# Issuing the output stores from GpSimd's queue in a window-attention kernel

## The chip, the cores and the metric

One core of a Trainium2 chip runs the kernel. The metric is the device time of one execution in microseconds (us), the median of several runs. PE is TensorE, DVE is VectorE, ACT is ScalarE, POOL is GpSimd and SP is SyncE, which here only issues DMAs. An engine's name with a q (SPq, POOLq) is its queue.

## The reference: what is computed

The input x has the shape (32, 16, 16, 96): 32 images of 256 positions with 96 channels, in float32. The output is x plus an attention layer of its group norm:

```
g   = group_norm(x, 32 groups of 3 channels, per image)
qkv = g @ Wqkv + bqkv                          (96 -> 288)
for each window of 16 consecutive positions and each of 3 heads of width 32:
    a = softmax(q k^T / sqrt(32) + bias)       (16 x 16, bias from a table of relative positions)
    o = a v
out = x + concat(o) @ Wm + bm
```

## The kernel before, in words

The work is cut into 16 chunks of 512 positions (two images). A chunk is laid out as 4 blocks of 128 positions: a tile of 128 partitions by 4 x 96 numbers, 192 KB. A chunk passes through five stages in five successive steps of a software pipeline, and there are 20 steps. In step s the engines work on chunk s (transposes of x, statistics for the group norm), chunk s-1 (normalisation `xn_t`, products for q, k and v), chunk s-2 (scores, softmax's maximum and exponential), chunk s-3 (product with v, division by the sum) and chunk s-4 (output product, residual sum, store). In the code `st.n(-4)` and the like are the counts that a semaphore reaches when the chunk so far back is done, and `st.has(-4)` says whether there is such a chunk.

The order of the work on each engine is written out by hand: each engine has a `step` function that issues its instructions in a fixed order, and semaphores tie the engines together. An engine goes through its queue strictly in order, so an instruction that waits holds all behind it.

- SP (lines 260 to 311): in step s it issues the load of chunk s+1 into one of four slots of `x_in` (line 266, waits for `x_kept`, which says that POOL has copied the slot's old content), then four copies of v into a block-diagonal tile (line 283, waits for ACT's `v_copied`), then the store of chunk s-4 out of one of four slots of `y_out` (line 274, waits for `y_ready`, POOL's residual sum). For the last chunk the sum is made by DVE (line 587) and the store waits for `y_tail`. At the end SP waits for all stores (line 311).
- POOL (lines 314 to 407): in step s it first makes the residual sum of chunk s-4 (line 363, after ACT's copy of y, line 435). Then come five small operations for chunk s that turn group statistics into `rstd` and `shift` (lines 374, 376, 379, 383, 385; the first waits for DVE's `group_copied`, line 619, and the last raises `norm_ready`). Then it copies x of chunk s-2 into `y_out` (line 405), which raises `x_kept`. For this copy it waits until the slot's earlier store has landed (line 398).
- ACT (lines 437 to 496): in step s it copies parts of k (line 445), normalises chunk s-1 as `xn_t` (line 458, waits for `norm_ready`), copies y of chunk s-4 out of PSUM (line 435), copies v (line 478), takes the exponential (line 484), and copies k and q (lines 426, 495, 496).
- PE: transposes of x (line 734, wait for the load), output product (line 763), scores (line 783), the second head's k (line 795, waits for `xn_t`), the product with v (line 817), group statistics (line 832), q (line 852), v (line 864).
- DVE: statistics, softmax's maximum and subtraction (lines 595, 602), group sums (line 619), division (line 639), transposes (lines 545 to 547, 651, 660).

After step 15 there is no chunk left to normalise, so the residual sums of the last chunks have no small operations behind them.

Of the kernel before, what the change touches and what calls it, by code (L numbers as in the profile page):

```python
# [38 lines left out]
X_SLOTS = 4  # L39
Y_SLOTS = 4  # L40


def build_preact_window_attention(nc, x, w_qkv, b_qkv, w_m, b_m, rel_table, out):
# [11 lines left out]
    NB = TOK // P  # L55
    PPB = P // PAIR
    PAIRS = TOK // PAIR
    CHUNKS = BATCH * IMG // TOK
# [5 lines left out]
    out_dram = out.rearrange("i h w c -> (i h w c)").rearrange("(n b p c) -> n p b c", b=NB, p=P, c=C)  # L64

    with ExitStack() as ctx:
        def sb(name, shape):
            return ctx.enter_context(nc.sbuf_tensor(name, shape, F32))
# [4 lines left out]
        def sem(name):  # L73
            return ctx.enter_context(nc.semaphore(name))
# [37 lines left out]
        y_out = sb("y_out", [P, Y_SLOTS, NB * C])  # L112
# [24 lines left out]
        rel_loaded = sem("rel_loaded")  # L137
        x_head_loaded = sem("x_head_loaded")
        x_loaded = [sem(f"x_loaded{i}") for i in range(X_SLOTS)]
        y_stored = [sem(f"y_stored{i}") for i in range(Y_SLOTS)]  # L140
        pool_consts = sem("pool_consts")
        pool_filled = sem("pool_filled")
# [45 lines left out]
        y_ready = sem("y_ready")  # L188
        y_tail = sem("y_tail")
# [70 lines left out]
        @block.sync  # L260
        def _(sp):
            def load(st, d):
                slot = (st.s + d) % X_SLOTS
                if st.after(d - X_SLOTS):
                    sp.wait_ge(x_kept, st.n(d - X_SLOTS))
                sp.dma_start(x_in[:, slot, :].rearrange("p (b c) -> p b c", b=NB), x_dram[st.chunk(d)]).then_inc(x_loaded[slot], 16)

            def store(st, d):
                slot = (st.s + d) % Y_SLOTS
                if st.added_in_place(d):  # L270
                    sp.wait_ge(y_tail, 2)
                else:
                    sp.wait_ge(y_ready, st.n(d))
                sp.dma_start(out_dram[st.chunk(d)], y_out[:, slot, :].rearrange("p (b c) -> p b c", b=NB)).then_inc(y_stored[slot], 16)

            def spread_v(st, d):
                par = (st.s + d) % 2
                sp.wait_ge(v_copied, st.n(d))
                if st.after(d - 2):
                    sp.wait_ge(pv_done, st.n(d - 2))  # L280
                for j in range(PPB):
                    rows = slice(j * PAIR, (j + 1) * PAIR)
                    sp.dma_start(v_bd[rows, par, j, :, :, :].rearrange("k b h e -> k (b h e)"),
                                 v_sb[rows, par, :, :, :].rearrange("k b h e -> k (b h e)")).then_inc(v_spread[par], 16)

            first = x_in[:, 0, :].rearrange("p (b c) -> p b c", b=NB)
            sp.dma_start(first[:, 0:NB // 2, :], x_dram[0][:, 0:NB // 2, :]).then_inc(x_head_loaded, 16)
            sp.dma_start(first[:, NB // 2:NB, :], x_dram[0][:, NB // 2:NB, :]).then_inc(x_loaded[0], 16)
            sp.dma_start(w_qkv_sb[0:C, :], w_qkv).then_inc(weights_loaded, 16)
            sp.dma_start(rel_sb[:, :], rel_table).then_inc(rel_loaded, 16)  # L290
            load(Step(1), 0)
            sp.wait_ge(dve_consts, 4)
            sp.dma_start(w_qkv_sb[C:C + 1, :], b_qkv.rearrange("(a n) -> a n", a=1)).then_inc(weights_loaded, 16)
            sp.dma_start(w_m_sb[0:C, :], w_m).then_inc(weights_loaded, 16)
            sp.dma_start(w_m_sb[C:C + 1, :], b_m.rearrange("(a n) -> a n", a=1)).then_inc(weights_loaded, 16)
            for c in range(2, X_SLOTS):
                load(Step(c), 0)
            sp.wait_ge(act_zeroed, 3)
            sp.wait_ge(dve_consts, 6)
            for s in range(2, STEPS):  # L300
                st = Step(s)
                if X_SLOTS <= s + 1 < CHUNKS:
                    load(st, 1)
                if st.at(3):
                    sp.wait_ge(pool_zeroed, 2)
                if st.has(-2) and not st.x_stays(-2):
                    spread_v(st, -2)
                if st.has(-X_SLOTS):
                    store(st, -X_SLOTS)
            for slot in range(Y_SLOTS):  # L310
                sp.wait_ge(y_stored[slot], 16 * (CHUNKS // Y_SLOTS))

        @block.gpsimd
        def _(pool):
# [35 lines left out]
            def add_residual(st):  # L350
                if st.has(-4) and not st.added_in_place(-4):
                    slot = (st.s - 4) % Y_SLOTS

                    if st.x_stays(-4):
                        residual_x = x_in[:, (st.s - 4) % X_SLOTS, :]
                        pool.wait_ge(x_loaded[(st.s - 4) % X_SLOTS], st.uses(-4, X_SLOTS))
                        pool.wait_ge(y_stored[slot], st.uses(-8, Y_SLOTS))
                    else:
                        residual_x = y_out[:, slot, :]
                        pool.wait_ge(x_kept, st.n(-4))  # L360
                    pool.wait_ge(y_copied, st.n(-4))
                    pool.sem_inc(pool_waited, 1)
                    nc.gpsimd.tensor_tensor(y_out[:, slot, :], y_sb[:, st.s % 2, :], residual_x, ALU.add).then_inc(y_ready, 1)  # L363

            def step(st):
                add_residual(st)
                if st.has(0) and not st.at(0):
                    par = st.s % 2
# [551 lines left out]
```

## Time and profile before

| what | value |
|---|---|
| median of 2 runs | 106.45 us (106.25 to 106.65) |
| the profiled execution | 106.93 us |
| its span, first to last instruction | 105.2 us |
| mean granted TensorE clock | 0.992 |

All rows below come from that one profiled execution. Its span is 105.2 us; the other 1.7 us lie around the span. Durations taken from rows are therefore to be compared with 106.93 us, and the runs without a profile lie 0.3 to 0.7 us below that. Starts are in us from the span's start.

### The profile page before, as it was taken

The page shows a single profiled execution, that of the slowest core. Times are in us where ns is not written, and L with a number is a line of the kernel's source. Part 1 is how long each engine was busy: PE and PEld are TensorE (multiplying, and loading weights), DVE is VectorE, ACT ScalarE, POOL GpSimd, SP SyncE. Part 2 cuts the span into 40 slices and gives each one's busy share as a digit, 9 for nine tenths or more (in the row PEclk, how much of TensorE's full clock was granted, in tenths as well). Part 3 has the DMA queues.
Part 4 walks back from the last instruction along what each step waited for, and adds up shares of the span by engine and source line. Part 5 has one row for each costly group of instructions (what it writes and reads, how often), then busy time and mean ns, then how long its engine had stood idle before and what let it go on. Part 6 is the DMA issues. An engine that isn't in the chain of part 4 may idle for free.

```text
span 105.2 us, 3921 instructions
## 1 busy us (share of the span) xinstructions
PE 95.8 (91%) x1436; PEld 77.9 (74%) x1436; DVE 90.9 (86%) x265; ACT 81.9 (78%) x169; POOL 53.3 (51%) x124
## 2 busy tenths in 40 slices
PE   5988896999999999999999999999999999998850
PEld 5686445797888888887978878879698887777650
DVE  5748699899989999999899899999899999989950
ACT  6976769597969797888979797979787979999210
POOL 6922897164637364637372736555464637400330
PEclk9999999999999999999999999999999999999996
DMA  1650012324442735362625444442753422320025
GB/s 50 156 150 0 0 26 58 101 54 94 115 109 65 164 81 130 88 159 46 152 61 136 118 119 107 118 99 48 180 132 87 103 56 58 94 81 0 3 75 150
DMA packets 19903, 9.53 MB, mean 91 GB/s; under 512 B 17995, under 2 KB 19884, under 8 KB 19884
## 3 DMA queue, kind: packets, MB, share of 16 engines
q1 hardware_dynamic: 19884, 9.29, 35.1%
q8 instruction: 11, 0.18, 0.8%
q14 instruction: 8, 0.07, 0.2%
HBM read 3.30 MB, written 3.15 MB: 61 GB/s over the span
## 4 chain that ended last, share of the span: by engine, by line
PE 42%; DVE 11%; DMA 8%; issue 6%; ACT 5%; POOL 2%; POOLq 1%; DVEq 0%; ACTq 0%
PE ps_y L763 9%; DMA x_in<-in_x_dram 8%; PE ps_s L783 7%; PE ps_q L852 6%; PE ps_ok L817 6%; PE ps_v L864 5%; PE ps_x L734 4%; PE ps_ok L795 3%; DVE o_t L660 2%; ACT v_bd L473 2%; DVE shifted L602 2%; DVE row_max L595 2%; DVE chan_parts L571 1%; DVE k_bd L547 1%; POOL y_out L405 1%
## 5 line engine op out<-in xcount | busy, mean ns | idle before, releaser
L363 POOL TENSOR_TENSOR y_out<-y_sb,y_out 128x384 f32<-128x384 f32 x14 | 14.0, 1001 | 25.2 <-ACT y_sb L435 19.0
L864 PEld LDWEIGHTS ps_v<-w_qkv_sb,xn_t 128*128 128x128 f32 x128 | 16.7, 191 | 7.2 <-issue 7.2
L864 PE MATMUL ps_v<-w_qkv_sb,xn_t 128*128 128x128 f32 x128 | 17.0, 276 | 0.0
L484 ACT ACTIVATE expd<-shifted 128x384 f32<-128x384 f32 (+1 forms) x17 | 8.5, 503 | 10.9 <-DVE shifted L602 9.9
L852 PE MATMUL ps_q<-xn_t,w_qkv_sb 128*128 128x512 f32 x30 | 16.9, 644 | 0.0
L795 PE MATMUL ps_ok<-xn_t,w_qkv_sb 128*32 128x512 f32 x32 | 16.7, 604 | 0.0
L458 ACT ACTIVATE xn_t<-ps_x,shift,rstd 96x256 f32<-96x256 f32 x31 | 15.8, 556 | 1.2 <-DVE shift L632 0.6
L817 PE MATMUL ps_ok<-v_bd,exp_t 128*32 128x132 f32 x360 | 16.6, 277 | 0.0
L763 PE MATMUL ps_y<-w_m_sb,o_t 128*128 128x96 f32 x120 | 16.3, 279 | 0.2 <-DVE o_t L660 0.2
L783 PE MATMUL ps_s<-k_bd,q_t 128*32 128x96 f32 x496 | 13.6, 248 | 2.7 <-ACT k_bd L445 1.4
L763 PEld LDWEIGHTS ps_y<-w_m_sb,o_t 128*128 128x128 f32 x120 | 14.5, 191 | 1.4 <-DVE o_t L660 0.8
L783 PEld LDWEIGHTS ps_s<-k_bd,q_t 128*32 128x32 f32 x496 | 10.5, 109 | 5.0 <-issue 4.9
L817 PEld LDWEIGHTS ps_ok<-v_bd,exp_t 128*32 128x32 f32 x360 | 12.8, 108 | 0.5 <-DMA v_bd<-v_sb 0.3
L571 DVE BATCH_NORM_STATS2 chan_parts<-ps_x 96x6 f32<-96x256 f32 x31 | 11.8, 419 | 1.1 <-PE ps_x L734 0.6
L383 POOL TENSOR_TENSOR rstd<-var_eps,mhalf_t 96x2 f32<-96x2 f32 x15 | 10.7, 714 | 2.3 <-POOL var_eps L379 2.1
L660 DVE STREAM_TRANSPOSE o_t<-o_n 96x512 f32<-96x512 f32 (+1 forms) x17 | 10.8, 639 | 0.0
L639 DVE TENSOR_TENSOR o_n<-ps_ok,o_rcp 96x512 f32<-96x512 f32 x15 | 10.3, 686 | 0.4 <-DVE o_rcp L611 0.2
L547 DVE STREAM_TRANSPOSE k_bd<-ps_v 32x128 f32<-32x128 f32 x32 | 9.9, 309 | 0.7
L445 ACT COPY k_bd<-k_t 32x128 f32<-32x128 f32 x32 | 9.4, 293 | 1.3 <-DVE k_t L545 0.7
L495 ACT COPY k_bd<-ps_q 32x512 f32<-32x512 f32 x16 | 9.3, 581 | 1.4 <-PE ps_q L849 0.9
L602 DVE TENSOR_TENSOR shifted<-ps_s,row_max 128x384 f32<-128x384 f32 (+1 forms) x16 | 8.7, 545 | 1.5
L496 ACT ACTIVATE q_t<-ps_q 96x512 f32<-96x512 f32 x16 | 9.5, 594 | 0.2
(91 smaller groups left out, 157.6 us busy)
## 6 DMA issues: line engine op xcount, KB each, us to landing
out_dram<-y_out SPq DMA_DIRECT2D x16, 192.0 KB, 2.3
x_in<-in_x_dram SPq DMA_DIRECT2D x15, 192.0 KB, 2.8
v_bd<-v_sb SPq DMA_DIRECT2D x56, 49.5 KB, 2.0
x_in<-in_x_dram SPq DMA_DIRECT2D x2, 96.0 KB, 2.3
w_qkv_sb<-in_L_conv_Wqkv_dram SPq DMA_DIRECT2D x1, 108.0 KB
w_m_sb<-in_L_conv_Wm_dram SPq DMA_DIRECT2D x1, 36.0 KB
rel_sb<-in_L_conv_rel_table_dram SPq DMA_DIRECT2D x1, 0.6 KB
w_qkv_sb<-in_L_conv_bqkv_dram SPq DMA_DIRECT2D x1, 1.1 KB
```

The costliest lines, as they stand in the source:

```text
L363: nc.gpsimd.tensor_tensor(y_out[:, slot, :], y_sb[:, st.s % 2, :], residual_x, ALU.add).then_inc(y_ready, 1)
L458: last = nc.scalar.activation(dst, src, ACT.Identity, bias=shift[:, par, i:i + 1], scale=rstd[:, par, i:i + 1])
L547: last = nc.vector.transpose(k_bd[2 * D:C, par, j::PPB, 2, :], ps_v[j * PAIR:(j + 1) * PAIR, :, 0:D])
L571: last = nc.vector.bn_stats(chan_parts[:, i, :], st.x_bank(0, i)[0:C, i * IMG:(i + 1) * IMG])
L602: nc.vector.tensor_tensor(shifted[:, rows, :], s_ps[part][:, rows, :], row_max[:, rows].unsqueeze(2).broadcast_to([P, (b1 - b0) * H, PAIR] ...
L660: nc.vector.transpose(o_t[0:C, par, b0 * P:b1 * P], o_n[:, b0:b1, :, :].rearrange("c b j d -> c (b j d)")).then_inc(o_ready, 1)
L763: last = nc.tensor.matmul(y_ps[:, b * C:(b + 1) * C], o[:, b, :], w_m_sb[:, :], start=True, stop=True)
L783: last = nc.tensor.matmul(pair_s.rearrange("q h k -> q (h k)"), q_t[:, par, n, :], k_bd[:, par, n, :, :].rearrange("r h k -> r (h k)"), st ...
L795: nc.tensor.matmul(ps_k1, w_qkv_sb[:, C + D:C + 2 * D], xn_t[:, par, :], start=True, stop=True, tile_position=(0, C)).then_inc(k1_done, 1)
L817: last = nc.tensor.matmul(st.o_ps(-3, part, b0, b1)[h * D:(h + 1) * D, b - b0, :, :], exp_t[:, par, b, h, :], v_bd[:, par, :, b, h, :], st ...
L852: nc.tensor.matmul(ps_q[:, :], w_qkv_sb[:, 0:C + D], xn_t[:, par, :], start=True, stop=True).then_inc(q_done, 1)
L864: last = nc.tensor.matmul(ps_v[:, b, :], xn_t[:, par, b * P:(b + 1) * P], w_qkv_sb[:, 2 * C - D:3 * C], start=True, stop=True)
```

## The change

POOL gets two more instructions behind each residual sum: a wait for its own sum (`y_ready`) and the DMA that stores the chunk, which raises the slot's `y_stored` as before. SP issues only the last chunk's store, which raises a semaphore of its own. SP's last waits are adapted: the slot of the last chunk counts one store less, and one wait for the new semaphore is added.

```diff
+        y_last_stored = sem("y_last_stored")
...
             def store(st, d):
                 slot = (st.s + d) % Y_SLOTS
-                if st.added_in_place(d):
-                    sp.wait_ge(y_tail, 2)
-                else:
-                    sp.wait_ge(y_ready, st.n(d))
-                sp.dma_start(out_dram[st.chunk(d)], y_out[:, slot, :].rearrange("p (b c) -> p b c", b=NB)).then_inc(y_stored[slot], 16)
+                sp.wait_ge(y_tail, 2)
+                sp.dma_start(out_dram[st.chunk(d)], y_out[:, slot, :].rearrange("p (b c) -> p b c", b=NB)).then_inc(y_last_stored, 16)
...
-                if st.has(-X_SLOTS):
+                if st.has(-X_SLOTS) and st.added_in_place(-X_SLOTS):
                     store(st, -X_SLOTS)
             for slot in range(Y_SLOTS):
-                sp.wait_ge(y_stored[slot], 16 * (CHUNKS // Y_SLOTS))
+                sp.wait_ge(y_stored[slot], 16 * (CHUNKS // Y_SLOTS - (1 if slot == Y_SLOTS - 1 else 0)))
+            sp.wait_ge(y_last_stored, 16)
...
                     nc.gpsimd.tensor_tensor(y_out[:, slot, :], y_sb[:, st.s % 2, :], residual_x, ALU.add).then_inc(y_ready, 1)
+                    pool.wait_ge(y_ready, st.n(-4))
+                    pool.dma_start(out_dram[st.chunk(-4)], y_out[:, slot, :].rearrange("p (b c) -> p b c", b=NB)).then_inc(y_stored[slot], 16)
```

## Rows read from the trace of the kernel before

**Rows 1.** The page, part 1: busy us, share of the span, instructions.

```profile
PE 95.8 (91%) x1436; PEld 77.9 (74%) x1436; DVE 90.9 (86%) x265; ACT 81.9 (78%) x169; POOL 53.3 (51%) x124
```

**Rows 2.** The page, part 4: the chain that ended last, shares by engine.

```profile
PE 42%; DVE 11%; DMA 8%; issue 6%; ACT 5%; POOL 2%; POOLq 1%; DVEq 0%; ACTq 0%
```

**Rows 3.** Windows, steps 4 to 15: us; engines' busy us (instructions); clock, DMA share, GB/s.

```profile
24.69:91.01 66.32, 64.99 (x1038) 53.99 (x1030) 62.11 (x178) 55.47 (x121) 36.12 (x84) 1.00 0.43 107
```

**Rows 4.** Timeline of POOL, one step: start, us, line, operation, [idle before <-releaser].

```profile
41.29 1.00 POOL L363 TENSOR_TENSOR y_out<-y_sb,y_out 128x384 f32<-128x384 f32 x1 [1.43 <-ACT y_sb L435]
42.64 0.19 POOL L374 TENSOR_TENSOR mean_sq<-group_stats 96x2 f32<-96x2 f32 x1 [0.34 <-DVE group_stats L619]
42.91 0.19 POOL L376 TENSOR_TENSOR var<-group_stats,mean_sq 96x2 f32<-96x2 f32 x1
43.30 0.22 POOL L379 TENSOR_SCALAR var_eps<-var 96x2 f32<-96x2 f32 x1 [0.19 <-POOL var L376]
...
44.46 0.19 POOL L385 TENSOR_TENSOR shift<-group_stats,rstd 96x2 f32<-96x2 f32 x1
44.91 0.50 POOL L405 COPY y_out<-x_in 128x384 f32<-128x384 f32 x1 [0.26 <-POOL shift L385]
46.83 1.00 POOL L363 TENSOR_TENSOR y_out<-y_sb,y_out 128x384 f32<-128x384 f32 x1 [1.41 <-ACT y_sb L435]
...
52.28 1.00 POOL L363 TENSOR_TENSOR y_out<-y_sb,y_out 128x384 f32<-128x384 f32 x1 [1.42 <-ACT y_sb L435]
```

**Rows 5.** Timeline of ACT in the same step.

```profile
44.65 0.60 ACT L445 COPY k_bd<-k_t 32x128 f32<-32x128 f32 x2
45.28 1.01 ACT L458 ACTIVATE xn_t<-ps_x,shift,rstd 96x256 f32<-96x256 f32 x2
```

**Rows 6.** Waits: engine and line that waited, releaser, total us, times, longest.

```profile
PEld ps_ok L795 <- ACT xn_t L458: 2.5, 13, 0.2
```

**Rows 7.** SP's store issues (line 274) and timeline of SP.

```profile
L274 SPq DMA_DIRECT2D out_dram<-y_out x16: 372/582/1563, 27.4 to 102.4; - x16
...
DMA to landing us min/median/max: 2.1/2.3/3.3
...
38.54 1.56 SPq L274 DMA_DIRECT2D out_dram<-y_out  x1
...
45.44 0.38 SPq L266 DMA_DIRECT2D x_in<-in_x_dram  x1
...
60.56 1.21 SPq L274 DMA_DIRECT2D out_dram<-y_out  x1
```

**Rows 8.** Groups by line and form: busy us, mean ns, idle before.

```profile
L363 POOL TENSOR_TENSOR y_out<-y_sb,y_out 128x384 f32<-128x384 f32 x14 | 14.0, 1001 | 25.2 <-ACT y_sb L435 19.0 <-issue 6.1
...
L602 DVE TENSOR_TENSOR shifted<-ps_s,row_max 128x384 f32<-128x384 f32 x15 | 8.4, 558 | 1.5
```

**Rows 9.** The loads (line 266): landing, who waited; one transpose on PE's timeline.

```profile
  PEld ps_x L734: 0.7, 2
  PE ps_x L734: 0.2, 1
...
DMA to landing us min/median/max: 2.4/2.8/4.4
...
49.63 0.64 PE L734 MATMUL ps_x<-ident,x_in 128*96 128x128 f32 x4
```

**Rows 10.** The end: timeline of all engines, then SP's last waits (line 311).

```profile
100.94 0.99 POOL L363 TENSOR_TENSOR y_out<-y_sb,x_in 128x384 f32<-128x384 f32 x1 [1.78 <-ACT y_sb L435]
...
101.96 0.92 SPq L274 DMA_DIRECT2D out_dram<-y_out  x2
...
L311 SPq EVENT_SEMAPHORE  x2: 17/22/28, 104.1 to 104.8; - x2
```

**Rows 11.** POOL's rstd, all steps, and DVE's timeline beside one of them.

```profile
L383 POOL TENSOR_TENSOR rstd<-var_eps,mhalf_t x15: 712/714/721, 11.4 to 87.8; 96x2 f32<-96x2 f32 x15
...
43.60 0.67 DVE L660 STREAM_TRANSPOSE o_t<-o_n 96x512 f32<-96x512 f32 x1
```

## The prediction

> **What bounds the kernel now.** I read four views in this order. The busy shares name no single engine: PE 91%, DVE 86%, ACT 78%, POOL 51% [rows 1]. The reader is to see that POOL, which gets the new work, looks half idle. The chain that ended last is only 42% PE; 11% is DVE, 8% DMA and 5% ACT [rows 2]: engines hand work round in a loop, and PE is merely the fullest. So I looked at the time per step. From the first residual sum (24.69 us) to the one that follows the last normalisation (91.01 us) lie 12 steps in 66.32 us, 5.53 us each, at granted clock 1.00, and POOL is busy only 36.12 us of it [rows 3]. Last, one such step on POOL [rows 4]: residual sum 41.29 to 42.29, then a chain of five small operations from 42.64 to 44.65 that ends in `shift`, then the copy of x from 44.91 to 45.41, and only then 1.41 us of idleness, until ACT has copied the next y. The idle time is thus not behind the residual sum, where the change puts its work: there it is 0.35 us.
>
> What hangs on that chain? `shift` goes to ACT's normalisation `xn_t` [rows 5]; the next instruction in ACT's order is the copy of y, and that copy releases the next residual sum [rows 4]. PE waits for `xn_t` before its K product in 13 steps, 0.19 us each [rows 6]. So this ring closes once per step: residual sum (POOL), five small operations (POOL), `xn_t` and y copy (ACT), residual sum. Whatever is put between its first two links lengthens it.
>
> **What the change removes.** SP loses 15 of its 16 store issues, 0.58 us in the median [rows 7], and their waits for the residual sum. Within a step SP's next work is the load, and it is issued at 45.44, 0.03 us after POOL's copy frees its slot [rows 4, 7]: the copy releases it, not SP's queue. The store issue was cover, not cost. What could be won is a shorter load, as the store now leaves earlier on another queue; but all that PE waits for in-loop loads is 0.7 + 0.2 = 0.9 us [rows 9]. I bound this term by 0 and -0.9 and take 0, because that loop gets no shorter while the ring above sets the period.
>
> **What it adds.** POOL gets, 15 times, a wait for its own residual sum and a DMA issue. Behind them on POOL's queue stand, in steps 4 to 15, the five small operations (ACT's `xn_t` waits for their result), the copy of x (SP's load waits for it), and the next residual sum. Twelve issues are followed by that chain; the three after step 15 are not.
>
> The ring with the new work, from [rows 4, 5]: residual sum 1.00; the wait on POOL's own result 0.15 (between the 0.08 from `mean_sq` to `var` and the 0.19 before `var_eps`, both waits of this sort); the issue, D; 0.08 to the next operation; 42.64 to 44.65, 2.01; the hand to ACT 0.10 (an estimate, from the same two gaps); from `xn_t`'s start at 45.28 to the next residual sum at 46.83, 1.55. Sum: 4.89 + D. Before the change the same ring has no D and takes 5.53 because it waits twice: 0.35 us for the group statistics, and 0.63 us in front of `xn_t`, from 44.65 to 45.28, while ACT is still in its two copies of k [rows 5]. These two waits are the whole cover: while D is under 5.53 - 4.89 = 0.64 us it is hidden; every microsecond above that costs one per step, 12 per run.
>
> **How long is D?** No row shows a DMA issued by POOL. The nearest rows are SP's issues of the same store, 0.37 to 1.56 us, which are my two ends [rows 7]. In the 12 steps ten take 0.58 or 0.59 us and two take 1.56 and 1.21, so the mean is (10 x 0.58 + 1.56 + 1.21) / 12 = 0.71. On one shape that both engines add or subtract (128x384), POOL takes 1001 ns and DVE 558, a ratio of 1.79 [rows 8]. If POOL is slower at an issue by the same ratio, D is 1.79 x 0.58 = 1.04 by the median and 1.79 x 0.71 = 1.28 by the mean. I take 1.15, between them; it is an estimate. It also presumes that POOL starts nothing else during D: its operations are seen strictly one behind the other [rows 4].
>
> On this a rule of the Trainium skill speaks against the change: DMA: Bandwidth & Descriptors, Specifications, gives about 1 us to the first byte for a DMA on GpSimd's path against about 0.6 us on SP's. By it D would be 0.58 x 1 / 0.6 = 0.97, an estimate, the ring 5.86 us and the time about 110.4. No run here shows a GpSimd issue yet; SP's 0.58 us agrees with the second figure.
>
> With D = 1.15 the ring is 6.04 us, 0.51 more than 5.53; 12 x 0.51 = 6.1 us.
>
> **What is late next?** The load. POOL's copy now ends 1.00 + 0.15 + 1.15 + 0.08 + 2.77 (42.64 to 45.41) = 5.15 us after the residual sum starts. The transpose it feeds stood at 49.63, 2.65 us ahead of its step's residual sum at 52.28 [rows 9, 4]; two longer steps on that is 12.08 - 2.65 = 9.43. That leaves the load 4.28 us, against 49.63 - 45.41 = 4.22 before: the same room, so no second cost. Landing takes 2.8 us in the median and 4.4 at most [rows 9].
>
> **The end.** SP issued stores 14 and 15 one behind the other from 101.96, in 0.92 us, as soon as POOL's sum was done at 101.93, and the last landed by 104.8 [rows 10]. Now SP issues store 15 alone, about 0.46 us earlier if DVE's sum is done as well, while POOL's store 14 ends its issue at 101.93 + 0.15 + 1.15 = 103.23 and, with the 2.3 - 0.58 = 1.72 us that a store takes after its issue [rows 7], lands at 104.95. I take 0 here; with D at its ends, -0.5 (store 15 is then last, at 101.96 + 2.3) to +0.6.
>
> **Sum.** The profiled execution took 106.93 us (span 105.2 and 1.7 around it); with 6.1 it would take 113.0. The median of the other runs is 106.45, 0.5 below the profiled one, so the forecast for a median is 106.45 + 6.1 = 112.5 us. With D at its ends: 0.37 gives no ring cost, about 106.0 after the end's -0.5; 1.56 gives a ring of 6.45, 12 x 0.92 = 11.0, plus 0.6, about 118.1.
>
> **Rivals.** (1) The issue is cheap or does not hold POOL, and D stays under 0.64. For it speaks that SP's issue can take 0.37. Then the ring keeps its 5.53 us, and the change is not slower: at best the loads' 0.9 and the end's 0.5 are won, 105.05 us; with a D between 0.64 and 0.82 the loss stays within 2%, up to 108.6. The point of decision is D = 0.64. Against it: POOL's small operations, which do nothing but multiply 96x2 numbers, already take 0.19 us each [rows 4], and a store is 4 x 128 runs of 384 bytes. (2) The issue holds POOL longer, at the extreme until the store has landed. If D is 2.3, a store's whole time to landing [rows 7], the ring is 7.19 us and the time 106.45 + 12 x 1.66 = 126.4 us. Against it: rstd on POOL takes 712 to 721 ns in all of 15 steps although DVE's transpose of o runs beside it, 43.60 to 44.27 [rows 11], so the two engines do not stop one another there. The Trainium skill (SBUF — State Buffer, the "DVE blocks DMA" trap) says that DVE in its two-port mode keeps GpSimd from writing descriptors; by that rule, if transposes were of this kind, up to 0.56 + 0.67 us more would come on D. The rows do not bear it out for POOL's arithmetic; descriptors they do not show.
>
> **How the numbers follow.** Forecast (D from 0.82 to 1.56, slower by more than 2%): 0.66. Rival 1 with the small costs next to it: 0.28, of which 0.04 for more than 2% faster, as its best case, 105.05, is only 1.3% below. Rival 2: 0.06. About 2% (2.1 us) is what a measurement of this kernel can tell from no change. So faster 0.04, same 0.24, slower 0.66 + 0.06 = 0.72. The range for 8 times in 10 runs from 106.0 (most of rival 1) to 116.5 (D = 1.45); the forecast's own range is 108.6 to 118.1.
>
> **What would show it.** Right: the stretch from the first residual sum to the 13th grows from 66.3 to about 72.5 us; POOL's gap between residual sum and `mean_sq` grows from 0.35 to about 1.4 us; ACT's `xn_t` now waits for POOL's `shift`; PE's wait in front of the K product grows from 0.19 to some 0.7 us; PEclk stays at 1.00. Wrong: steps of 5.53 us with the issue inside the 0.35 us gap (rival 1); gaps over 2 us (rival 2); or a longer step in which ACT does not wait for `shift`, which would mean another ring, such as a late load. A granted clock under 1.00 in the steps would be a cost that I have not counted.

## The result, and the profile after

The changed kernel takes 112.05 us in the median of 11 runs (111.29 to 114.91). All runs of the kernel before now number 10, with a median of 108.9 us (106.25 to 109.68). The ratio is 1.0489 with an interval of 1.043 to 1.0548: slower by some 5.2 us. Executions of either kernel are at times 2 to 3 us longer, in the profiles that show it (e1, e2, e5, e9, e10) all in the head, ahead of any store: the ratios leave these out (which leaves three runs of the kernel before in this one), the medians don't, and of such a profile only the later stretches are read. The profiled execution took 110.98 us, with a span of 109.3 us, against 106.93 and 105.2.

Busy shares and the chain that ended last, from the page of the changed kernel:

```profile
PE 96.8 (89%) x1436; PEld 78.4 (72%) x1436; DVE 91.2 (83%) x265; ACT 81.8 (75%) x169; POOL 66.4 (61%) x139
...
POOL 25%; issue 16%; ACT 15%; PE 5%; DVE 3%; POOLq 1%; ACTq 0%
POOL y_out L362 8%; ACT xn_t L459 6%; POOL out_dram L364 6%; POOL rstd L384 5%; ACT y_sb L436 4%; ACT v_bd L474 2%; POOL var_eps L380 2%; POOL mean_sq L375 2%; PE ps_ok L796 2%; PE ps_ok L818 2%; POOL shift L386 1%; POOL var L377 1%; DVE o_t L661 1%; PE ps_y L764 1%; ACT k_bd L446 1%
```

POOL is still the least busy of the four engines, yet it now leads the chain with 25%, where PE had 42% [rows 2]. The second line names the links in order of their share: residual sum, `xn_t`, the store's issue (`out_dram` L364), `rstd`, the y copy.

Where the 4.05 us between the two profiled executions lie is read from windows cut at the first residual sum, and at the one that follows the last normalisation (us; busy us; clock, DMA share, GB/s):

```profile
0.00:24.36 24.36, 21.25 (x274) 16.41 (x277) 19.24 (x63) 19.31 (x34) 14.25 (x38) 1.00 0.27 67
24.36:94.68 70.32, 65.96 (x1038) 54.13 (x1030) 62.86 (x179) 55.38 (x121) 46.78 (x96) 1.00 0.37 101
94.68:109.30 14.62, 9.62 (x145) 7.89 (x135) 9.12 (x25) 7.12 (x16) 5.37 (x6) 0.93 0.17 55
```

The 12 steps take 70.32 us instead of 66.32 [rows 3], so 4.0. The head gives -0.33 (24.36 against 24.69) and the end +0.43 (14.62 against 105.20 - 91.01 = 14.19). PE, DVE and ACT are busy as long as before within 1 us: none of them has more work to do, they wait longer. The clock is 1.00 in the steps.

One step on POOL (start, us, line, operation, idle before):

```profile
42.30 1.00 POOL L362 TENSOR_TENSOR y_out<-y_sb,y_out 128x384 f32<-128x384 f32 x1 [0.82 <-ACT y_sb L436]
43.60 0.84 POOL L364 DMA_DIRECT2D out_dram<-y_out  x1 [0.29 <-DVE group_stats L620]
44.47 0.21 POOL L375 TENSOR_TENSOR mean_sq<-group_stats 96x2 f32<-96x2 f32 x1
...
46.32 0.19 POOL L386 TENSOR_TENSOR shift<-group_stats,rstd 96x2 f32<-96x2 f32 x1
46.76 0.50 POOL L406 COPY y_out<-x_in 128x384 f32<-128x384 f32 x1 [0.26 <-POOL shift L386]
48.09 1.00 POOL L362 TENSOR_TENSOR y_out<-y_sb,y_out 128x384 f32<-128x384 f32 x1 [0.82 <-ACT y_sb L436]
```

From residual sum to residual sum: 48.09 - 42.30 = 5.79 us. Behind the sum stand 0.29 us of waiting and 0.84 us of issue, and `mean_sq` starts 1.17 us after the sum's end, where it was 0.35 [rows 4]. The idle time in front of the sum has shrunk from 1.41 to 0.82. ACT, at the start of that same step:

```profile
39.78 0.60 ACT L446 COPY k_bd<-k_t 32x128 f32<-32x128 f32 x2 [0.22 <-DVE k_t L546]
40.76 1.01 ACT L459 ACTIVATE xn_t<-ps_x,shift,rstd 96x256 f32<-96x256 f32 x2 [0.39 <-POOL shift L386]
```

ACT's copies of k are done at 40.38, and `xn_t` waits on for `shift` (0.39); before, ACT came out of them last [rows 5]. The whole program's waits say how often (total us, times, longest):

```profile
PEld ps_ok L796 <- ACT xn_t L459: 6.4, 14, 0.9
...
ACT xn_t L459 <- POOL shift L386: 4.2, 11, 0.8
...
PE ps_ok L796 <- ACT xn_t L459: 3.3, 9, 0.7
...
POOL out_dram L364 <- DVE group_stats L620: 2.7, 9, 0.3
...
POOL out_dram L364 <- POOL y_out L362: 1.8, 6, 0.3
...
PEld ps_ok L818 <- DMA v_bd<-v_sb: 1.0, 3, 0.4
```

`xn_t` waits for `shift` 11 times. PE's weight loads wait for `xn_t` 6.4 us in 14 steps, 0.46 us each, where it was 2.5 us in 13 [rows 6], and behind them its products now wait too, 3.3 us in 9 steps; the two waits lie beside each other and do not add up. Ahead of the issue 15 waits of 0.3 us are put down to two releasers; by the program it waits for the sum in all of them. The last row is new in its size. The DMA issues, first POOL's store (line 364), then SP's copies of v (line 281), then SP's loads (line 267):

```profile
L364 POOL DMA_DIRECT2D out_dram<-y_out x15: 767/844/1007, 25.7 to 105.8; - x15
...
DMA to landing us min/median/max: 2.5/3.1/4.4
...
DMA to landing us min/median/max: 1.8/2.3/3.8
...
DMA to landing us min/median/max: 2.4/2.5/3.5
```

For comparison, the copies of v in the kernel before (line 283):

```profile
  PEld ps_ok L817: 0.3, 1
...
DMA to landing us min/median/max: 1.8/2.0/3.2
```

A store now takes 3.1 us from issue to landing instead of 2.3 [rows 7], the v copies 2.3 instead of 2.0, and the loads 2.5 instead of 2.8, with no wait of PE for a load in a step any more [rows 9]. The end, by the timeline and by the closing instructions:

```profile
104.53 0.99 POOL L362 TENSOR_TENSOR y_out<-y_sb,x_in 128x384 f32<-128x384 f32 x1 [0.73 <-ACT y_sb L436]
...
105.50 0.40 SPq L272 DMA_DIRECT2D out_dram<-y_out  x1
105.81 0.77 POOL L364 DMA_DIRECT2D out_dram<-y_out  x1 [0.29 <-POOL y_out L362]
...
L66 POOLq DRAIN  x1: 3247/3247/3247, 105.8 to 105.8; - x1
...
L309 SPq EVENT_SEMAPHORE  x1: 2437/2437/2437, 106.0 to 106.0; - x1
```

SP has seen POOL's stores landed at 106.0 + 2.44 = 108.44; POOL's closing drain ends at 105.8 + 3.25 = 109.05, 0.6 us later, and the span closes behind it.

### The profile page after: what moved, and what is told of

The parts are those of the page before. It is cut to its first block, busy times and chain, and to the rows that moved or that the text cites. A ratio compares the mean times of both kernels' runs of the same rounds, so it can differ in the third digit from the quotient of the medians.

```text
span 109.3 us, 3921 instructions
## 1 busy us (share of the span) xinstructions
PE 96.8 (89%) x1436; PEld 78.4 (72%) x1436; DVE 91.2 (83%) x265; ACT 81.8 (75%) x169; POOL 66.4 (61%) x139
## 3 DMA queue, kind: packets, MB, share of 16 engines
q1 hardware_dynamic: 11964, 6.34, 22.8%
## 4 chain that ended last, share of the span: by engine, by line
POOL 25%; issue 16%; ACT 15%; PE 5%; DVE 3%; POOLq 1%; ACTq 0%
POOL y_out L362 8%; ACT xn_t L459 6%; POOL out_dram L364 6%; POOL rstd L384 5%; ACT y_sb L436 4%; ACT v_bd L474 2%; POOL var_eps L380 2%; POOL mean_sq L375 2%; PE ps_ok L796 2%; PE ps_ok L818 2%; POOL shift L386 1%; POOL var L377 1%; DVE o_t L661 1%; PE ps_y L764 1%; ACT k_bd L446 1%
## 5 line engine op out<-in xcount | busy, mean ns | idle before, releaser
L364 POOL DMA_DIRECT2D out_dram<-y_out x15 | 12.8, 852 | 4.5 <-DVE group_stats L620 2.7
```

The lines of the kernel that those rows point to most:

```text
L364: pool.dma_start(out_dram[st.chunk(-4)], y_out[:, slot, :].rearrange("p (b c) -> p b c", b=NB)).then_inc(y_stored[slot], 16)
```

## The experiments

The theory: the ring of residual sum, small operations, `xn_t` and y copy sets the period, and what counts is that wait and issue stand inside it. The rivals: the extra DMA on POOL costs by itself (POOL's time, descriptors, traffic) wherever it stands; the wait is the cost; the end is.

**Off the ring, same work (e1_after_copy).** POOL issues the same 15 stores, behind its copy of x.

```diff
-                    pool.wait_ge(y_ready, st.n(-4))
-                    pool.dma_start(out_dram[st.chunk(-4)], ...).then_inc(y_stored[slot], 16)
...
                     nc.gpsimd.tensor_copy(y_out[:, slot, :], x_in[:, (st.s - 2) % X_SLOTS, :]).then_inc(x_kept, 1)
+                if st.has(-4) and not st.added_in_place(-4):
+                    slot = (st.s - 4) % Y_SLOTS
+                    pool.wait_ge(y_ready, st.n(-4))
+                    pool.dma_start(out_dram[st.chunk(-4)], ...).then_inc(y_stored[slot], 16)
```

> POOL issues the same 15 stores, but behind its copy of x, where it idled 1.41 us a step before the change, instead of behind the residual sum. Theory (the issue costs because it stands in the ring sum - small operations - normalisation - y copy): an issue of 0.85 us and at most 0.3 of wait fit into the idle 1.41 us, so the steps go back to 5.53 us and the time to that of before, ratio 0.99 to 1.01. Rival (the stores cost by themselves, as GpSimd's DMAs or as a second queue, wherever they stand): as slow as the change, ratio 1.04 to 1.05.

Measured: ratio 1.0048 [1.0009, 1.0087]. POOL's timeline, and the window of the 12 steps:

```profile
42.01 0.50 POOL L404 COPY y_out<-x_in 128x384 f32<-128x384 f32 x1 [0.26 <-POOL shift L384]
42.49 0.86 POOL L408 DMA_DIRECT2D out_dram<-y_out  x1
44.01 1.00 POOL L362 TENSOR_TENSOR y_out<-y_sb,y_out 128x384 f32<-128x384 f32 x1 [0.67 <-issue]
45.26 0.19 POOL L373 TENSOR_TENSOR mean_sq<-group_stats 96x2 f32<-96x2 f32 x1 [0.25 <-DVE group_stats L622]
...
27.07:93.34 66.27, 64.62 (x1039) 53.95 (x1032) 62.12 (x178) 55.39 (x121) 46.25 (x97) 1.00 0.39 104
```

The issue lasts just as long (0.86) and POOL is busy just as long (46.25 us against 46.78), but the steps take 66.27 us, as before the change. What the issue uses here is the idle time in front of the sum, of which 0.67 us is left. So neither POOL's work nor the DMA itself costs the 4 us; their place does. The 0.5% that is left is of the size of this kernel's end, which keeps POOL's last stores: 14.66 us against 14.19.

**The wait alone (e2_wait_only).** The kernel before, with POOL's wait for its own sum; SP stores.

```diff
                     nc.gpsimd.tensor_tensor(y_out[:, slot, :], y_sb[:, st.s % 2, :], residual_x, ALU.add).then_inc(y_ready, 1)
+                    pool.wait_ge(y_ready, st.n(-4))
```

> The kernel before, SP's stores and all, with only POOL's wait for its own residual sum added. Theory: a wait of some 0.3 us stays under the 0.35 us that POOL waits for the group statistics there anyway and under the ring's 0.64 us of cover: ratio 1.00 within 0.5%. Rival (the wait for the sum is what costs, not the issue): most of the change's loss, ratio over 1.03.

Measured: ratio 0.9981 [0.995, 1.0012], and 65.82 us for the steps:

```profile
44.05 1.00 POOL L363 TENSOR_TENSOR y_out<-y_sb,y_out 128x384 f32<-128x384 f32 x1 [1.40 <-ACT y_sb L436]
45.34 0.19 POOL L375 TENSOR_TENSOR mean_sq<-group_stats 96x2 f32<-96x2 f32 x1 [0.28 <-DVE group_stats L620]
...
27.55:93.37 65.82, 64.76 (x1030) 53.86 (x1022) 62.18 (x178) 55.38 (x121) 36.09 (x84) 1.00 0.43 106
```

`mean_sq` waits 0.3 us here anyway [rows 4]. By itself the wait costs nothing; the next two kernels show what it costs beside the issue.

**The issue without the wait (e4_previous, e9_previous_sp_end).** Behind the sum of chunk s-4, POOL stores the chunk summed a step earlier, so the wait has long been met. The first kernel issues the last two of POOL's stores together at the end, the second leaves the last four chunks to SP. The lines of the second:

```diff
-                    pool.wait_ge(y_ready, st.n(-4))
-                    pool.dma_start(out_dram[st.chunk(-4)], ...).then_inc(y_stored[slot], 16)
+                    c = st.s - 5
+                    if 0 <= c < CHUNKS - Y_SLOTS:
+                        pool.wait_ge(y_ready, c + 1)
+                        pool.dma_start(out_dram[c], ...).then_inc(y_stored[c % Y_SLOTS], 16)
```

> POOL issues in the same place, behind the residual sum, but the store of the chunk before, so that the wait for the sum is over long since; the two last of POOL's stores go out together at the end. Theory: the ring loses the 0.29 us between sum and issue and is 1.00 + 0.05 + 0.85 + 0.03 + 2.03 + 0.04 + 1.54 = 5.54 us, no longer than the 5.53 of before; with up to 0.8 us at the end, ratio 1.00 to 1.015. Rival (the 0.29 us belong to every issue, and the wait is no part of it): ring 5.79 us as in the change, ratio 1.04 or more.

> As the run with the previous chunk's store, which came out slower than expected although its steps took 5.46 us, but with SP storing chunks 12 to 15, so that the end is that of before. Theory (the place in the ring is free once the 0.29 us wait is gone; that run lost its time at the end, where two issues follow one another, and ahead of the first store): ratio 0.99 to 1.01, steps of 5.45 to 5.54 us. Rival (something else of GpSimd's stores behind the sum costs time): ratio over 1.02.

Measured: ratios 1.0393 [1.0339, 1.0448], outside what was expected, and 1.0102 [1.0039, 1.0166], just past its edge. The first kernel's POOL timeline, then its head, steps and end:

```profile
42.99 1.00 POOL L362 TENSOR_TENSOR y_out<-y_sb,y_out 128x384 f32<-128x384 f32 x1 [0.82 <-ACT y_sb L438]
43.94 0.86 POOL L366 DMA_DIRECT2D out_dram<-y_out  x1
44.83 0.20 POOL L377 TENSOR_TENSOR mean_sq<-group_stats 96x2 f32<-96x2 f32 x1
...
0.00:26.48 26.48, 23.58 (x274) 18.42 (x277) 19.87 (x63) 19.32 (x34) 14.24 (x38) 1.00 0.26 62
26.48:92.74 66.26, 64.89 (x1039) 54.04 (x1030) 62.12 (x178) 55.38 (x121) 45.38 (x96) 1.00 0.39 104
92.74:108.10 15.36, 9.62 (x145) 7.88 (x134) 9.41 (x26) 7.11 (x16) 5.97 (x7) 0.93 0.21 66
```

The issue now starts as the sum ends, with no 0.29 us between, and the steps are back at 66.26 us. The same issue in the same place is hidden once the wait is gone: the cover is just that thin. The loss is elsewhere: the end is 15.36 us (two issues together, +1.2), and the head is 26.48 us, 1.8 longer than before, ahead of the first store, so that total can't be laid to the edit; the two make up the 2.9 us by which its span is longer. With SP's end the second kernel comes to 1.0102, and what its steps still lose has two places: ten take 5.46 to 5.62 us, one 6.54 and one 6.03. The waits in the first of these (44.30 to 50.84):

```profile
DVE o_rcp L617 <- PE ps_ok L823: 1.1, 1, 1.1
PEld ps_ok L823 <- DMA v_bd<-v_sb: 1.1, 1, 1.1
```

PE waits 1.1 us there for a copy of v, and 6.54 - 5.46 = 1.08. That copy was in flight from 40.89 to 45.02, 4.13 us instead of some 2, and beside it flew POOL's store issued at 39.79, which landed 4.9 us later. Ahead of the step of 6.03 us PE waits 0.6 us for a load that took 4.1 us to land. So a second cost exists that the theory did not have: a store sent behind the sum can meet SP's v copies, and in this kernel a load was late as well.

**The steps alone, the end alone (e5_steps_only, e6_end_only).** The changed kernel with POOL storing chunks 0 to 11 and SP the last four; and the reverse, SP storing 0 to 11 and POOL only 12 to 14, where the condition below is `st.s >= CHUNKS`.

```diff
-                    pool.wait_ge(y_ready, st.n(-4))
-                    pool.dma_start(out_dram[st.chunk(-4)], ...).then_inc(y_stored[slot], 16)
+                    if st.s < CHUNKS:
+                        pool.wait_ge(y_ready, st.n(-4))
+                        pool.dma_start(out_dram[st.chunk(-4)], ...).then_inc(y_stored[slot], 16)
```

> POOL stores chunks 0 to 11 as in the change; SP stores 12 to 15 as before. Theory: the 12 stores in the ring are nearly all of the loss, 12 x 0.26 to 0.33 = 3.1 to 4.0 us, and the end gives back about 0.4 us: ratio 1.03 to 1.045. Rival (the end, with its software issue and longer landing, is a large part): ratio under 1.025.

> SP stores chunks 0 to 11 and 15 as before; POOL stores 12 to 14. Theory: no POOL issue has small operations behind it, so only the end can change: the last store leaves by 0.29 + 0.77 us of POOL instead of SP's 0.37, and lands later, 0.4 to 0.6 us in all: ratio 1.003 to 1.008. Rival (any use of GpSimd's DMA has a price of its own): ratio over 1.01.

Measured: e5's ratio is 1.042 [1.037, 1.047], with 70.69 us for the steps and 14.10 for the end; its v copies land after 2.5 us, and PE waits 1.2 us for them. e6 gave a median of 108.27 of 4 runs (lowest 107.07) beside 106.78 (lowest 105.90), and no ratio; its profile has 65.92 us for the steps and 14.32 for the end. Its closing instructions:

```profile
L66 POOLq DRAIN  x1: 2739/2739/2739, 102.3 to 102.3; - x1
```

That drain ends at 105.04 while SP's last wait is over at 104.9: in e6 POOL's drain comes last by 0.1 us, in the changed kernel by 0.6. So the steps carry most of the loss, 0.042 x 106.45 = 4.5 us of 5.2; the end costs between 0.1 and 0.4 in these profiles.

**The issue doubled, on and off the ring (e3_two_halves, e10_halves_after_copy).** Each store in two halves of two blocks; behind the sum in the first kernel, behind the copy of x (and SP's end) in the second. The counts of the slots' semaphores, doubled with it, are left out here.

```diff
-                    pool.dma_start(out_dram[st.chunk(-4)], ...).then_inc(y_stored[slot], 16)
+                    y = y_out[:, slot, :].rearrange("p (b c) -> p b c", b=NB)
+                    for b in range(0, NB, NB // 2):
+                        pool.dma_start(out_dram[st.chunk(-4)][:, b:b + NB // 2, :], y[:, b:b + NB // 2, :]).then_inc(y_stored[slot], 16)
```

> The change with each of POOL's stores cut into two issues of two blocks, 96 KB and 256 runs of 384 bytes each. If an issue has a fixed price, the ring grows by another 0.85 us to 6.65 and the time by 10 us over the change (some 121 to 122). If the price goes with the runs, two halves cost what one whole costs and the time stays within 1 us of the change.

> The two half stores per chunk of the run that took 120.6 us, about 1.46 us of issues, but behind the copy of x, and SP storing 12 to 15. Theory: there POOL has 1.41 us of idleness, so at most 0.1 us a step is too much: ratio 1.00 to 1.015. Rival (POOL's issues cost by their number, wherever they stand): ratio about 1.13.

Measured: e3 takes 120.63 us in a single run, just under the 121 to 122 of a wholly fixed price. Its POOL, and the window of its 12 steps:

```profile
44.78 1.00 POOL L362 TENSOR_TENSOR y_out<-y_sb,y_out 128x384 f32<-128x384 f32 x1 [0.82 <-ACT y_sb L438]
46.08 1.54 POOL L366 DMA_DIRECT2D out_dram<-y_out  x2 [0.30 <-POOL y_out L362]
47.64 0.21 POOL L377 TENSOR_TENSOR mean_sq<-group_stats 96x2 f32<-96x2 f32 x1
...
25.02:103.43 78.41, 64.96 (x1039) 54.04 (x1030) 62.85 (x179) 54.36 (x121) 55.40 (x109) 1.00 0.34 90
```

The pair takes 1.54 us where one issue took 0.84, and a step takes 78.41 / 12 = 6.53 instead of 5.86: each microsecond more of issue is a microsecond more of step. The window of e10's 12 steps:

```profile
27.89:94.39 66.50, 65.15 (x1030) 53.84 (x1022) 62.33 (x178) 55.62 (x121) 54.75 (x109) 1.00 0.39 105
```

Off the ring the same pair costs nothing, 66.50 us: a first step of 6.67 us is made up for by the next five, of 5.21 to 5.36. (e10's runs: median 109.14 of 4, lowest 106.36, beside 106.68 and 105.97 for the kernel before; there is no ratio.) This is the sharpest pair of the study: the same 24 issues in the steps, 12 us apart by place alone.

**A shorter issue (e8_long_runs).** POOL stores each partition's 384 numbers as one run of 1536 bytes instead of four of 384; the rows of a stored chunk then stand in another order.

```diff
+    out_rows = out.rearrange("i h w c -> (i h w c)").rearrange("(n p f) -> n p f", p=P, f=NB * C)
...
-                    pool.dma_start(out_dram[st.chunk(-4)], y_out[:, slot, :].rearrange(...)).then_inc(y_stored[slot], 16)
+                    pool.dma_start(out_rows[st.chunk(-4)], y_out[:, slot, :]).then_inc(y_stored[slot], 16)
```

> The change with POOL's 15 stores written as 128 runs of 1536 bytes instead of 512 runs of 384, so the output's rows stand in another order in those chunks (the permutation of the rows is left out). If an issue has a fixed price, POOL's issue stays at 0.85 us and the time within 0.5 us of the change. If the price goes with the runs, the issue falls to about 0.25 us, under the ring's cover, and the time to that of before.

Measured: 109.59 us in a single run, 68.71 us for the steps. The issue:

```profile
L366 POOL DMA_DIRECT2D out_dram<-y_out x15: 557/645/803, 26.1 to 104.6; - x15
```

With a quarter of the runs the issue is 0.20 us shorter, so its price is mostly fixed, and the typical step falls by 0.21, from 5.79 to 5.58. Steps of 6.13, 6.18 and 5.94 us remain, and PE waits 1.4 us in all for v copies, 0.7 of it in the step of 6.18: the second cost is not the issue's length.

**The best place (e7_copy_sp_end).** e1 with the last four stores left to SP.

```diff
+                if st.has(-4) and st.s < CHUNKS:
+                    slot = (st.s - 4) % Y_SLOTS
+                    pool.wait_ge(y_ready, st.n(-4))
+                    pool.dma_start(out_dram[st.chunk(-4)], ...).then_inc(y_stored[slot], 16)
```

> POOL stores chunks 0 to 11 behind its copy of x; SP stores 12 to 15. Theory: nothing of the issue is in the ring, the end is that of before, and SP's loads no longer share their queue with a store: ratio 0.985 to 1.00, at best the 0.9 us that PE waits for loads. Rival (the store's own traffic by GpSimd slows loads and copies of v): ratio over 1.01.

Measured: ratio 1.0021 [0.9988, 1.0054], no gain. The window of its 12 steps, then its v copies (line 284):

```profile
24.51:90.28 65.77, 64.55 (x1039) 54.06 (x1031) 62.24 (x178) 55.39 (x121) 46.35 (x97) 1.00 0.39 105
...
DMA to landing us min/median/max: 1.8/2.0/3.1
```

Here the v copies land as before the change, and PE waits neither for them nor for a load in the steps. The steps are 0.55 us shorter in this profile than in [rows 3], but so are those of e2 (65.82 us), whose stores are all SP's, and the timed ratio shows no gain: what the loads' wait was worth stays within the interval. No version beat the kernel before.

## Why the prediction was right, point by point

**The ring: right.** Its signs came, the lengths among them smaller than forecast: the 12 steps take 70.32 us (forecast 72.5), `mean_sq` starts 1.17 us after the sum (1.4), `xn_t` waits for `shift`, PE waits 0.46 us for `xn_t` (0.7), and the clock stays at 1.00. e1 and e10 show that the place decides, e3 and e8 that the step follows the issue's length.

**Its size: the term D was too large.** The ring was put at 4.89 + 1.15 = 6.04 us and measured 5.79. By links, forecast to measured: issue 1.15 to 0.85, own wait 0.15 to 0.29, next operation 0.08 to 0.03, small operations 2.01 to 2.03, hand to ACT 0.10 to 0.04, `xn_t` to sum 1.55 to 1.54; together -0.26. Scaling SP's issue by the ratio of POOL's and DVE's arithmetic [rows 8] was wrong: 0.84 / 0.58 [rows 7] is 1.45, not 1.79. The Trainium skill (DMA: Bandwidth & Descriptors, Specifications), by whose two latencies the prediction gave 0.97 and 110.4 us as an estimate, was nearer to the measured 0.84. That is no confirmation of it: a latency to the first byte is not the time for which an issue holds its engine, and SP's 0.58 us, which the prediction set beside the page's second figure, is of that other kind too.

**The wait on the own result: too small by half.** 0.15 was taken from gaps between two operations [rows 4]; between a sum and an issue it is 0.29 to 0.31. e4 and e9 show what it weighs: without it the typical step is 5.46 instead of 5.79.

**Cover: right in place, too large in size.** The forecast compared with the mean step, 5.53, of [rows 3]. Seven of the 12 steps before take 5.45 or 5.46 us, as that from 46.83 to 52.28 [rows 4], and five 5.54 to 5.70. The typical step is the one that the typical 5.79 is to be held against, and by measured links the cover beside D is then 5.46 - (5.79 - 0.85) = 0.52, not 0.64. e8 bears it out: its issue of 0.645 us should have been hidden but for 0.01 us, and its typical step is 0.12 longer than 5.46.

**Sum of the steps.** 12 x (5.79 - 5.46) = 4.0 us, not 6.1, and 4.0 is what the window shows. The longer steps nearly cancel: the five of before lie 0.8 us in all above 5.46, and the two after 0.8 us above 5.79, the first by 0.54 (its issue took 1.01, and `var_eps` stood 0.37 us longer behind `var`) and one by 0.26, in which PE waits 0.4 us for a v copy.

**"What is late next? The load": right that it is not; what I overlooked is the v copies.** They stand on SP's queue, and I asked of every queue but not of what flies at the same time. With stores behind the sum their landing is 2.3, 2.5, 2.3 and 2.3 us (changed kernel, e5, e4, e9), behind the copy 2.1 and 2.0 (e1, e7), before 2.0; e8, though behind the sum, has 2.0 in the median but 3.9 at most and the largest wait of PE, 1.4 us in all. The Trainium skill (DMA: Bandwidth & Descriptors, Issuing engines are not separate DMA queues) says that DMAs of all issuing engines run on the same 16 engines and interleave; the late copies are in line with that, and do not prove it. e10, behind the copy but in halves, has 2.2 and a wait of 0.7 us, so place alone doesn't rule it out. That the two meet is seen in single steps; that the meeting as such delays the copies is argued, not tried by itself.

**The end: 0 was taken, 0.1 to 0.4 came in the profiles**, inside -0.5 to +0.6, but by another way: not the landing of store 14 as SP sees it, but POOL's own closing drain. SP has seen all stores landed 2.9 us after the end of POOL's last sum in both kernels (101.93 to 104.8 [rows 10], 105.52 to 108.44).

**Rivals.** (1) fell: D is 0.84, above 0.64, and POOL starts nothing beside it. (2) fell: the longest issue is 1.01 us and the stores land at 3.1. The port rule of the Trainium skill (SBUF — State Buffer, the "DVE blocks DMA" trap) would have added up to 1.2 us on D: issues stay between 0.77 and 1.01 us in all 15 places, so no row here shows it.

**Left open.** The timed loss is 5.2 us (4.6 to 5.8), the profiled one 4.05; the profiled execution is the fastest of the changed kernel's. Other profiles close most of the gap. e5 has the changed kernel's steps and takes 70.69 us for them; e2 and e6 have SP's stores in the steps and take 65.82 and 65.92. By pairs, the steps lose 4.0 to 4.9 us, as e5 does in timed runs (3.9 to 5.0), and the end adds 0.1 to 0.4. Part of what differs from run to run is PE's wait for v copies (1.0 us in the changed kernel's profile, 1.2 in e5's); that this is all of it is not shown.

The median of 112.05 us lies 0.5 us from the forecast of 112.5; by the ratio the change costs 5.2 us where 6.1 was forecast. That the total is closer than its terms is luck: D was too large by 12 x 0.3 = 3.6 us, the cover, with the longer wait in it, by 12 x 0.12 = 1.4, and the one error hid part of the other.

## What to carry to other kernels

An engine that is half idle has room for a DMA issue only where its idle time lies: follow what the next instructions on its queue release, and put the issue behind the last one that anybody waits for. Count an issue with the wait on its own engine's result (0.29 + 0.84 us here), since the wait that costs nothing alone costs in full once the issue has used up the cover. When a transfer moves in time, ask which other transfer then flies beside it.

## What the runs showed of the hardware that was not expected

The length of a POOL issue is mostly fixed: 0.645 us for 128 runs of 1536 bytes, 0.726 for 256 of 384 (half a store), 0.844 for 512 of 384, in the medians of three kernels, or by these three about 0.5 ns a run on some 0.6 us. The first issue of the changed kernel takes 1.007.

The same store becomes other packets on the two queues. The page's queue lines, of the changed kernel:

```profile
q1 hardware_dynamic: 11964, 6.34, 22.8%
q0 software_dynamic: 960, 2.95, 8.3%
```

and of the kernel before:

```profile
q1 hardware_dynamic: 19884, 9.29, 35.1%
```

SP's queue loses (19884 - 11964) / 15 = 528 packets a store; POOL's has 960 / 15 = 64 of 3 KB. The stores now go as fewer packets, and the two queues together take 31.1% of the DMA engines where it was 35.1, yet a store lands after 3.1 us instead of 2.3 [rows 7].

POOL's closing drain lasts until after its own stores have landed: 3.25 us here, 2.74 in e6, against 1.09 us in the kernel before, where POOL issued none.
